# The second experts ahead of the dense branch, and a token group's sums, norms and residual during the next group's dense matmuls

## The edit

The experts run right after routing; the dense branch comes last. Routing makes the table on chip: with `c = row // 39` and `b = row % 39`, one-hot tiles of `c` (128 wide) and of `b` times token or weight (2 x 39 wide) are multiplied by TensorE and summed over the 32 token-and-choice tiles; table and owners stay in SBUF. The gate and up weights of the dense branch are loaded during the experts. In the dense branch, during the steps of group q, the experts' rows of group q-1 are picked, and both parts are sized, scaled, added and stored, spread over 12 of the 16 steps; for the last group some of it is done ahead, the rest behind the last matmul. Streams of ScalarE, VectorE and GpSimd are written out for all steps where they were partly loops.

```diff
 def route1(...):
+            c(nc.vector.tensor_scalar(cd[:], rowf[:], -(slots - 1) / 2, 1.0 / slots, ALU.add, ALU.mult))
...
+            nc.vector.tensor_tensor(one[:].rearrange("p n k b -> p (n k) b"),
+                                    bd[:].rearrange("p n k -> p (n k)").unsqueeze(2).broadcast_to(flat),
+                                    digit_b[:].unsqueeze(1).broadcast_to(flat), ALU.is_equal).then_inc(one_ready, 1)
+            for k in range(NT // LT):          # NT = 16, LT = 4, TOP = 2, slots = 39
+                at = slice(LT * k, LT * k + LT)
+                nc.vector.tensor_tensor(L[:, at].rearrange("p n k c -> p (n k) c"),
+                                        cd[:, at].rearrange("p n k -> p (n k)").unsqueeze(2).broadcast_to(tall),
+                                        digit_c[:].unsqueeze(1).broadcast_to(tall), ALU.is_equal).then_inc(L_ready, 1)
...
+            pe.wait_ge(R_weight, 1)
+            for i in range(NT):
...
+                for k in range(TOP):
+                    last = nc.tensor.matmul(ps_l[:, 0:2 * slots], L[:, i, k, :],
+                                            R[:, i, k, :, :].rearrange("p v b -> p (v b)"),
+                                            start=(i == 0 and k == 0), stop=(i == NT - 1 and k == TOP - 1))
...
 def dense_ffn(...):          # sync
             load(0)
-            for k in range(4):
-                weights(k)
+            for k in range(4):
+                part = slice(k * IC // 4, (k + 1) * IC // 4)
+                sp.dma_start(wd[:, part, :], ...).then_inc(d_in[k], 16)
             load(1)
-            clear_sums(sp, S, zeros, cleared)
...
                              # scalar, in each step behind hidden()
+        def background(q, ic):
+                b = q - 1
+                if q > 0:
+                    if ic == 4:
+                        sqrt(dsq[:, sums(b)], 4 * b + 1)
+                    if ic == 6:
+                        sqrt(msq[:, pair(b, 0)], 4 * b + 2)
+                    if ic == 9:
+                        sqrt(msq[:, pair(b, 1)], 4 * b + 3)
+                    if ic == 11:
+                        sqrt(ssq[:, sums(b)], 4 * b + 4)
...
                              # vector, in each step behind hidden()
+            def size(x, tiles):
+                n = len(tiles)
+                for k, tile in enumerate(tiles):
+                    ins = nc.vector.bn_stats(st[:, k, :], tile)
+                c(ins)
+                for k in range(n):
+                    ins = nc.vector.bn_aggr(ag[:, k, :], st[:, k, :])
+                c(ins)
+                c(nc.vector.tensor_tensor(mean2[:, 0:n], ag[:, 0:n, 0], ag[:, 0:n, 0], ALU.mult))
+                nc.vector.scalar_tensor_tensor(out=x, in0=ag[:, 0:n, 1], scalar=RMS_EPS, in1=mean2[:, 0:n],
+                                               op0=ALU.add, op1=ALU.add).then_inc(sized, 1)
...
+                if q > 0:
+                    if ic == 3:
+                        size_dense(b)
+                    if ic == 5:
+                        size_picked(b, 0)
+                        invert(dsq[:, sums(b)], 4 * b + 1)
+                        for t in range(TT):
+                            scale_dense(b, t)
+                    if ic == 6:
+                        invert(msq[:, pair(b, 0)], 4 * b + 2)
+                        add_pair(b, 0)
+                    if ic == 9:
+                        size_picked(b, 1)
+                    if ic == 10:
+                        invert(msq[:, pair(b, 1)], 4 * b + 3)
+                        add_pair(b, 1)
+                    if ic == 11:
+                        for t in range(TT):
+                            dve.wait_ge(summed, TT * b + t + 1)
+                        size(ssq[:, sums(b)], [dd[:, t, :] for t in range(TT)])
+                    if ic == 12:
+                        invert(ssq[:, sums(b)], 4 * b + 4)
+                        for t in range(TT):
+                            finish(b, t)
...
                              # gpsimd, in each step behind downs()
+                if q > 0:
+                    if ic == 2:
+                        gather_first(b, 0)
+                    if ic == 3:
+                        gather_second(b, 0)
+                    if ic == 7:
+                        gather_first(b, 1)
+                    if ic == 8:
+                        gather_second(b, 1)
+                    if ic == 13:
+                        for t in range(TT):
+                            add_to_residual(b, t)
+                if q == NQ - 1:
+                    if ic == 11:
+                        gather_first(q, 0)
+                    if ic == 12:
+                        gather_second(q, 0)
+                    if ic == 15:
+                        gather_first(q, 1)
...
             downs(STEPS - 1, 1, IC - 1)
-            pool.wait_ge(scattered, 16 * 2 * NT)
+            gather_second(NQ - 1, 1)
+            for t in range(TT):
+                add_to_residual(NQ - 1, t)
...
 def experts_resident(...):   # sync; picks, norms and sums of the tail are gone
+            for n in range(blocks):
                 keep(n)
+                if n in FETCH_AT:    # (2, 6, 10, 14): a quarter of the gate and up weights, 2 MB
+                    fetch(FETCH_AT.index(n))
...
 def ffn1(...):
-    dense_ffn(nc, io, S, rowi, pair)
+        w = o.sb("w", [P, 2, HC, io["f1_w_gate"].shape[1]])
+        experts_resident(nc, io, S, tab, ow, w)
+        dense_ffn(nc, io, S, K["gate"], rowi, w, out)
```

More of the change, by code:

```diff
@@ L1141, in clear_sums, with route1 @@
     eng.dma_start(S["xg"][NTOK:NTOK + P], zeros[:]).then_inc(done, 16)
-def route1(nc, io, X, K, S, mean, rstd, rowi, pair, out):
+def route1(nc, io, X, K, S, mean, rstd, rowi, tab, owni, out):
     ident = K["ident"]
@@ L1183, in route1 @@
         ioe = r.sb("ioe", [P, E])
-        tok = r.sb("tok", [P, NT], I32)
-        first = r.sb("first", [P, slots, 2], I32)
+        tokc = r.sb("tokc", [P, NT])
+        wgt = r.sb("wgt", [P, NT, TOP])
+        digit_c = r.sb("digit_c", [P, P])
+        digit_b = r.sb("digit_b", [P, slots])
+        cd = r.sb("cd", [P, NT, TOP])
+        bd = r.sb("bd", [P, NT, TOP])
+        L = r.sb("L", [P, NT, TOP, P])
+        one = r.sb("one", [P, NT, TOP, slots])
+        R = r.sb("R", [P, NT, TOP, 2, slots])
         counts = r.sb("counts", [P, 4, E])
@@ L1239, in _ @@
             nc.gpsimd.memset(upper[:], 1.0).then_inc(made, 1)
-            nc.gpsimd.memset(first[:], 0).then_inc(made, 1)
+            nc.gpsimd.iota(digit_c[:], [[1, P]], base=0, channel_multiplier=0,
+                           allow_small_or_imprecise_dtypes=True).then_inc(made, 1)
             pool.wait_ge(made, 3)
@@ L1264, in _ @@
             tiles(pool, nothing, dense)
+            pool.wait_ge(one_ready, 1)
+            nc.gpsimd.tensor_tensor(R[:, :, :, 1, :].rearrange("p n k b -> p (n k) b"),
+                                    one[:].rearrange("p n k b -> p (n k) b"),
+                                    wgt[:].rearrange("p n k -> p (n k)").unsqueeze(2).broadcast_to([P, NT * TOP, slots]),
+                                    ALU.mult).then_inc(R_weight, 1)
         @block.sync
@@ L1334, in _ @@
             nc.scalar.activation(e2[:], e2[:], ACT.Exp).then_inc(e_ready, 1)
+            act.wait_ge(one_ready, 1)
+            for i in range(NT):
+                nc.scalar.activation(R[:, i, :, 0, :], one[:, i, :, :], ACT.Copy, scale=tokc[:, i:i + 1]).then_inc(R_tok, 1)
         @block.vector
@@ L2334, with dense_ffn @@
 SQUARE_AT, ROOT_AT = 8, 12
-def dense_ffn(nc, io, S, rowi, pair):
+def dense_ffn(nc, io, S, gate, rowi, w, out):
     I = io["f1_w_gate"].shape[1]
@@ L2366, in dense_ffn @@
         g = r.sb("g", [P, 2, TG])
-        h = r.sb("h", [P, TG])
         hp = r.sb("hp", [P, 2, 2, TG], F32R)
-        out = r.sb("out", [P, 2, T])
+        post = r.sb("post", [P, 3, T])
+        dd = r.sb("dd", [P, TT, T])
+        mm = r.sb("mm", [P, 2, T])
+        st = r.sb("st", [P, TT, 6])
+        ag = r.sb("ag", [P, TT, 2])
+        mean2 = r.sb("mean2", [P, TT])
+        dsq = r.sb("dsq", [P, NT])
+        msq = r.sb("msq", [P, NT])
+        ssq = r.sb("ssq", [P, NT])
         ps_g = r.ps("ps_g", [P, 2, 512])
@@ L2393, in dense_ffn @@
         copied = [r.sem("copied_a"), r.sem("copied_d")]
-        stored = [r.sem("stored_a"), r.sem("stored_d")]
+        post_in = r.sem("post_in")
+        gated_post = r.sem("gated_post")
+        m_in = [r.sem(f"m_in{k}") for k in range(2)]
+        m_summed = [r.sem(f"m_summed{k}") for k in range(2)]
+        dv = r.sem("dv")
+        squared = r.sem("squared")
+        sized = r.sem("sized")
+        root = r.sem("root")
+        inverted = r.sem("inverted")
+        d_scaled = r.sem("d_scaled")
+        m_scaled = r.sem("m_scaled")
+        summed = r.sem("summed")
+        finished = r.sem("finished")
+        stored = [r.sem(f"stored{k}") for k in range(NQ)]
         block = r.block()
@@ L2412, in past, with picked_tile, pair, sums @@
```

(249 more changed lines are left out.)

173 lines of the change are left out of this document (45 added, 128 removed).

## The program it belongs to

```python
def _L1_ffn_ref(hidden_states, ...):            # hidden_states = layernorm(x)
    dense_in = _rms(hidden_states, rn_pre1)
    dense_out = _gelu_tanh(dense_in @ w_gate) * (dense_in @ w_up) @ w_down   # 512 -> 2048 -> 512
    dense_out = _rms(dense_out, rn_post1)
    xr = _rms(x) * router_scale * ROOT
    probs = softmax(xr @ router_w)
    top_w, top_i = top_k(probs, 2)              # normalized, times per_expert_scale
    moe_in = _rms(hidden_states, rn_pre2)
    g = einsum('th,ehm->tem', moe_in, we_gate)  # 8 experts, 512 -> 256 -> 512
    u = einsum('th,ehm->tem', moe_in, we_up)
    eo = einsum('tem,emh->teh', _gelu_tanh(g) * u, we_down)
    moe_out = _rms(einsum('te,teh->th', aff, eo), rn_post2)
    return _rms(dense_out + moe_out, rn_post)
x = x + tanh(g_ffn[1]) * _L1_ffn_ref(layernorm(x), ...)
```

## Where the time went without the edit

| | |
|---|---|
| median of the runs | 2490.35 us |
| profiled execution | 2492.66 us |
| its span | 2491.0 us |
| TensorE busy | 2024.4 us (81%) |
| VectorE busy | 1159.6 us (47%) |
| ScalarE busy | 851.6 us (34%) |
| GpSimd busy | 947.6 us (38%) |
| mean granted TensorE clock | 0.853 |

### Its profile

How to read it: one execution, slowest core, us unless ns; L and a number is a source line. 1 busy time by engine, 2 the same in 40 slices (tenths; PEclk the granted TensorE clock), 3 DMA queues, 4 the chain that set the end, 5 groups by cost and what they waited for, 6 DMA issues and landing times. The chain is left out here.

```text
span 2491.0 us, 32924 instructions
## 1 busy us (share of the span) xinstructions
PE 2024.4 (81%) x9076; PEld 1222.7 (49%) x9076; DVE 1159.6 (47%) x2115; ACT 851.6 (34%) x1574; POOL 947.6 (38%) x1015
## 2 busy tenths in 40 slices
PE   4758999997669999971949995499999999799950
PEld 2422223222555555531934543488787878555520
DVE  6977888884561111115325555633333333111325
ACT  1115666665212222210125553133333333235323
POOL 2322333332054444434413433454545454322226
PEclk9978999999689999995555555599999999899985
DMA  4453434341529999986866651980101000382238
GB/s 149 163 122 68 94 91 93 90 89 41 203 70 285 296 299 304 305 211 192 246 164 120 124 114 40 321 328 0 51 0 51 0 18 0 114 296 93 89 93 147
DMA packets 250023, 347.14 MB, mean 139 GB/s; under 512 B 36572, under 2 KB 151740, under 8 KB 249916
## 3 DMA queue, kind: packets, MB, share of 16 engines
q1 hardware_dynamic: 198052, 263.79, 36.1%
q0 software_dynamic: 26416, 57.20, 10.0%
q10 hardware_dynamic: 25472, 25.17, 4.1%
HBM read 240.64 MB, written 105.43 MB: 139 GB/s over the span
## 5 line engine op out<-in xcount | busy, mean ns | idle before, releaser
L797 DVE TENSOR_REDUCE sm_negm<-sm_ps_m 128x1 f32<-128x512 f32 x512 | 329.5, 688 | 79.5 <-PE sm_ps_m L692 77.5
L770 ACT ACTIVATE sm_P<-sm_ps_s 128x1024 f32<-128x1024 f32 x256 | 248.2, 1021 | 143.5 <-PE sm_ps_s L701 142.1
L2586 POOL TENSOR_TENSOR dn_wp<-dn_w,dn_wm 128x1024 fp32r<-128x1024 f32 x64 | 154.2, 2409 | 245.2 <-DVE dn_wm L2527 245.2
L692 PE MATMUL sm_ps_m<-sm_K,sm_Q 105*128 105x512 bf16 x512 | 182.1, 398 | 39.2 <-DMA sm_K<-scr_mk 22.5
L2471 PE MATMUL dn_ps_g<-dn_dT,dn_wp 128*128 128x512 f32 x768 | 187.0, 393 | 29.2 <-POOL dn_wp L2586 29.1
L2457 PE MATMUL dn_ps_o<-dn_wdp,dn_hp 128*128 128x512 f32 x768 | 184.8, 390 | 5.5 <-DVE dn_hp L2547 5.5
L2541 DVE TENSOR_TENSOR dn_h<-dn_g,dn_ps_u 128x512 f32<-128x512 f32 x64 | 44.0, 688 | 304.2 <-ACT dn_g L2503 304.2
L2471 PE MATMUL dn_ps_u<-dn_dT,dn_wp 128*128 128x512 f32 x768 | 184.5, 389 | 0.0
L1572 PE MATMUL m0e_ps_g<-m0e_wgu,m0e_xeT 128*128 128x384 f32 x512 | 176.9, 489 | 0.0
L2471 PEld LDWEIGHTS dn_ps_g<-dn_dT,dn_wp 128*128 128x128 f32 x768 | 145.4, 190 | 61.0 <-issue 28.8
L2457 PEld LDWEIGHTS dn_ps_o<-dn_wdp,dn_hp 128*128 128x128 f32 x768 | 143.9, 188 | 36.7 <-issue 6.6
(11 more groups left out here) (369 smaller groups left out, 3553.0 us busy)
## 6 DMA issues: line engine op xcount, KB each, us to landing
m0e_wgu<-in_L_ffn_wg SPq DMA_DIRECT2D x64, 384.0 KB, 6.6
m0e_wgu<-in_L_ffn_wu SPq DMA_DIRECT2D x64, 384.0 KB, 8.1
m0e_wdn<-in_L_ffn_wd SPq DMA_DIRECT2D x64, 384.0 KB, 6.6
sm_Q<-scr_qs SPq DMA_DIRECT2D x192, 64.0 KB
sm_K<-scr_ks SPq DMA_DIRECT2D x192, 64.0 KB
mx_ks<-scr_xT ACTq DMA_DIRECT2D x24, 512.0 KB, 12.7
mx_qs<-scr_xT SPq DMA_DIRECT2D x24, 512.0 KB
scr_o<-f1e_oe SPq DMA_DIRECT2D x39, 256.0 KB, 2.0
```

Source lines behind the costliest of these rows:

```text
L692: nc.tensor.matmul(ps_m[:, bank(place(k)), :], Q[0:MAXROW, u, h, t * P:t * P + P], Kk[0:MAXROW, u, h, :], start=True, stop=True).then_inc( ...
L770: nc.scalar.activation(Pe[:, 2 * (s % 2) + hp, :, :], ps_s[:, hp, :, :], ACT.Exp)\
L797: nc.vector.tensor_reduce(negm[:, u % 2, k:k + 1], ps_m[:, bank(place(k)), :], AX.X, ALU.max, negate=True).then_inc(m_read, 1)
L2586: nc.gpsimd.tensor_tensor(wp[:, u, 1], w[:, :, :, bass.ds(P * ic, P)], wm[:], ALU.subtract)\
```

## Expected

It took the kernel as a chain of stages with barriers, TensorE unbroken in the experts and idle for 89 us in the tail. Sum: 2490 - 59 - 14 + 9 + 6 = 2432 us, range 2408 to 2458.

## On the chip

The kernel now needs 2.5% less time.

The kernel after takes 2426.65 us (median of 4 runs, 2421.94 to 2430.59), the kernel before 2488.97 us beside it; the ratio is 0.9754, with a 95% interval of 0.9729 to 0.9779. The profiled execution took 2429.74 us.

What follows compares the result with a forecast made beforehand.

Steps and rivals of the forecast that it cites:

- The tail, predicted 30 us instead of 89, minus 59: After the last matmul: only one group of four tiles stays, three quarters move under dense matmuls; 30 us instead of 89.
- The stage starts, minus 14: TensorE's waits before first dense matmul (28.6 us) and experts (nearly 20): early weights and on-chip table save 14 us in all.
- Routing, plus 9: Building the table on chip: five larger comparisons about 7 us, with last small matmuls and table copy 9 us added.
- The dense branch, plus 6: Background pieces of 3 to 5.5 us in dense steps: charged 2 us per group, 6 us in all.
- the 5 us free in a step: Dense branch: VectorE's mask comes 8.2 us before its matmuls, 3.1 needed for mask and GpSimd's subtraction; some 5 us free.
- the rival of the prediction: Dense branch: engines waiting for one another hold TensorE 2.5 us per background step, 68 instead of 6, 2494 us; slower: 0.03.

## Looking back

### Why the prediction was right, and where its terms were off

The main cause of the gain is the tail. Before, TensorE had nothing to do for the last 88.6 us, while sixteen tiles were picked, sized, scaled, added and stored. Now twelve of them are done during the dense matmuls, and 29.5 us remain for the last four. With everything of the change kept but this overlap, the tail was 83.6 us and the kernel took 2475.84 us, a ratio of 0.9939 to the kernel before where the change has 0.9754. So the overlap carries 46 us by those ratios (8 us either way), 54 by the two tails.

- **The tail, predicted 30 us instead of 89, minus 59.** The total is right, 29.5 instead of 88.6, but its parts cancel. The terms given (1.4 for copies, 19 for squares, roots and scalings, 8 for four adds in flight) make 28.4, not 30. Measured, the work up to the issue of the last two adds took 17.6 us instead of 20.4, and from there to the end it was 11.9 instead of 8.
- **The stage starts, minus 14.** The two came to 37.3 us before and to 23.6 after. No working stood behind the 14, so that it fits is in part luck. Of the 28.6 us read as a fetch of activations and weights, 11.0 were routing's own work on VectorE; the stage start was 17.6. By the traces, the dense branch's wait inside its own stage fell by 9.2 us, to 8.4, with the weights fetched during the experts; the experts' fell by only 1.5, to 11.0, with the table on chip; and 3.0 came from the end of the stage ahead, 7.2 us before and 4.2 after. No run takes these apart.
- **Routing, plus 9.** Right in kind, off in size by half: it grew by 18.0 us. The prediction had VectorE's comparisons at 7 us and 2 for the last products and the table copy. By the elements of the row that it used (312 in 0.48 us) the comparisons come to 8.2, and they took 8.2, one of them stretched from 1.2 to 3.3 beside GpSimd's product. What was mis-sized is the products on TensorE: 32 of them, each two matmuls of 0.22 us, 13.9 us in all, begun after GpSimd's 3.2 us and ended 10.6 us after VectorE's last one-hot tile. With a quarter of the products, routing took 27.8 us instead of 34.6. The granted clock was 0.50 throughout, the 1.2 GHz level, and TensorE had waited 13.2 us before. The Trainium skill, "TensorE: Matmul & The Clock Gate", section "What's actually happening", gives 1.2 GHz as the state of an idle array and 2.4 GHz as that of a busy one. The trace agrees only for the start: TensorE was busy for 13.94 of 14.10 us, and the clock stayed at the lower level to the end. Here the measurement decides.
- **The dense branch, plus 6.** Wrong in sign: it became 6.7 us shorter. The branch runs in 4 groups of 512 tokens with 16 steps each, and the background work of a group is done in the steps of the next. The prediction charged 2 us a group for pieces that outgrow the 5 us free in a step; they cost 0.4 us a group, 1.2 in all. The free time was a little less than 5: the heaviest piece, 4.8 us on VectorE, left TensorE no room, and with the pieces that follow it three steps of each group were 0.1 to 0.2 us longer. With the work of three groups left out altogether no step was longer, and the dense branch took 525.0 us against 526.0. So the rival of the prediction, 2.5 us for each of 27 background steps, did not come either. And a gain was overlooked: at three group bounds two output buffers were held by their stores to DRAM, and TensorE waited, 1.8 us at the longest. By the lengths of the steps that cost 2.6 us a bound, 7.8 in all. The waits were gone even in a kernel that kept the stores to DRAM, but from four buffers. So 7.8 less and 1.2 more make the 6.6 to 6.7 us.

The two large misses, 9 us too little and nearly 13 too much, cancel to within 4 us. So the mechanism, the tail under the matmuls, was right, and that the total of -63 us lies within 5 of the -58 expected is in part luck.

### What to carry to other kernels

A stage in which the busiest engine never waits is room for another stage's work on the other engines. The test is the lead of each buffer over its use, per step: here 8.2 us of lead, 3.1 of them needed for the mask and GpSimd's subtraction, took pieces of up to 4.8 us at a cost of 0.4 us a group. Before adding work there, look at the waits that the stage already has, since the new buffers may remove them. And price small matmuls behind an idle stretch from rows at the lower clock, counted as the trace counts them: 32 products were 64 matmuls, and the largest new cost.

### What the hardware showed that was not expected

In the heaviest background step VectorE's low-part subtraction took 1.60 us, where 58 of the 64 in the dense branch take 0.69 or 0.70, while GpSimd ran its own subtraction; a VectorE product with one operand in PSUM, beside another GpSimd subtraction 1.4 us earlier, kept its 0.69. From the timeline of the kernel after:

```profile
2050.30 0.69 DVE L2625 TENSOR_TENSOR dn_g<-dn_g,dn_ps_u 128x512 f32<-128x512 f32 x1 [1.27 <-ACT dn_g L2551]
...
2051.24 1.47 POOL L2813 TENSOR_TENSOR dn_wdp<-dn_wd,dn_dm 128x512 fp32r<-128x512 f32 x1
...
2051.67 1.60 DVE L2631 TENSOR_TENSOR dn_hp<-dn_g,dn_hm 128x512 fp32r<-128x512 f32 x1
...
2053.78 0.17 DVE L2665 RECIPROCAL dn_msq<-dn_msq 128x2 f32<-128x2 f32 x1 [0.51 <-ACT dn_msq L2560]
```

The Trainium skill, "SBUF — State Buffer", section "Who interferes with whom", says that a VectorE instruction with two SBUF inputs contends with a GpSimd instruction that reads SBUF. The trace agrees: all six long subtractions of the kernel after (1.24 to 1.60 us) and all three of the kernel before (1.6 us) lie beside a GpSimd subtraction, and none of the short ones does. Routing shows it too: of four equal comparisons the one beside GpSimd's 3.2 us product took 3.3 us, the others 1.2. No run isolates it. In the step shown it cost nothing, as VectorE's next instruction waited 0.51 us for ScalarE anyway.
